# Four slots instead of two for the scattered output rows of two layers, and another order of SyncE's transfers in a graph network

### What is the reference?

```python
h = relu(layernorm(x))
x = x + L2(h)   # msg = relu([h[dst], h[src], attr, u] @ W1.T + b1); agg = segment_sum(msg, dst)
                # relu([h, agg, u] @ W2.T + b2)
h = relu(layernorm(x))
x = x + L3(h)   # per edge: scores of q[src] with k[dst] + attr @ Wek, softmax over edges of one src,
                # out = (self_c - segment_sum(a * v, src)) @ Wout + bout
```

### Which lines change?

The tiles `ot` and `out_idx` of the second layer and `o` of the third have four slots, with four `written` semaphores. VectorE, ScalarE and GpSimd run the second layer as a ring of four, where `half` hands the stages with two slots their old slot and count. SyncE's order in the second layer becomes: stores of x3 (lag 5), of h5 (lag 6 instead of 5), of the turned h5 (lag 7), of the attributes (lag 4 instead of 3), and then the loads (lags 1 and 3).

```diff
--- before.py
+++ after.py
@@ -1754,7 +1754,7 @@
             h_turned = sem("l2_h_turned")
             h_copied = sem("l2_h_copied")
             h_turned_stored = sem2("l2_h_turned_stored")
-            written = sem2("l2_written")
+            written = sem4("l2_written")
             encoded = sem("l2_encoded")
             counted = sem("l2_counted")
             taken = sem("l2_taken")
@@ -1769,7 +1769,7 @@
                 onehot_lo = tile("onehot_lo", [P, 2, J, LO], F16)
                 key_row = tile("key_row", [P, 2, ROWS])
                 idx = tile("idx", [P, 2, J], U32)
-                out_idx = tile("out_idx", [P, 2, J], U32)
+                out_idx = tile("out_idx", [P, 4, J], U32)
                 hs = tile("hs", [P, 2, J, D])
                 mask = tile("mask", [P, 2, ROWS + 2], BF16)
                 attr = tile("attr", [P, 2, J, D])
@@ -1785,7 +1785,7 @@
                 h5 = tile("h5", [P, 2, J, D])
                 h5_t = tile("h5_t", [P, 2, ROWS])
                 attr_by_tile = tile("attr_by_tile", [P, 2, ROWS])
-                ot = tile("ot", [P, 2, J, D])
+                ot = tile("ot", [P, 4, J, D])
                 stats = tile("stats", [P, 2, 2, 6])
                 std = tile("std", [P, 2, J])
                 scale = tile("scale", [P, 2, J])
@@ -1820,9 +1820,11 @@
                                 sp.wait_ge(x_done, g - 1)
                             sp.dma_start(x2[:, s, :], block_rows(x2_own, g)).then_inc(x_landed[s], 16)
 
-                        def store(g, k, s, first):
+                        def store_x(g, k, s, first):
                             sp.wait_ge(x_done, g + 1)
                             sp.dma_start(block_rows(x3_table, g), flat(x3[:, s])).then_inc(x_stored[s], 16)
+
+                        def store_h(g, k, s, first):
                             sp.wait_ge(h_done, g + 1)
                             sp.dma_start(block_rows(h5_own, g), flat(h5[:, s])).then_inc(h_stored[s], 16)
 
@@ -1838,7 +1840,7 @@
                             sp.wait_ge(h_copied, g + 1)
                             sp.dma_start(h5_turned_rows[bass.ds(g * P, P), :], h5_t[:, s, :]
                                          ).then_inc(h_turned_stored[s], 16)
-                        ring_loop(sp, NG, 2, [(1, load), (3, load_x), (3, store_attr), (5, store), (7, store_turned)])
+                        ring_loop(sp, NG, 2, [(5, store_x), (6, store_h), (7, store_turned), (4, store_attr), (1, load), (3, load_x)])
                         all_landed(sp, attr_stored, NG)
                         all_landed(sp, tiled_stored, NG)
                         all_landed(sp, h_turned_stored, NG)
@@ -1861,9 +1863,9 @@
                             for j in range(J):
                                 pool.indirect_dma_start(out, bass.IndirectOffsetOnAxis(ap=out_idx[:, s, j:j + 1], axis=0),
                                                         ot[:, s, j, :], None).then_inc(written[s], 16)
-                        ring_loop(pool, NG, 2, [(1, fetch), (6, write)])
+                        ring_loop(pool, NG, 4, [(1, half(fetch)), (6, write)])
                         for n, sm in enumerate(written):
-                            pool.wait_ge(sm, 16 * J * uses(NG, 2, n))
+                            pool.wait_ge(sm, 16 * J * uses(NG, 4, n))
 
                     @block.vector
                     def _(dve):
@@ -1906,19 +1908,20 @@
 
                         def factors(g, k, s, first):
                             dve.wait_ge(std_ready, g + 1)
-                            if not first:
+                            c = s % 2
+                            if not (first and s < 2):
                                 dve.wait_ge(h_done, g - 1)
-                            dve.reciprocal(scale[:, s, :], std[:, s, :]).then_inc(scale_done, 1)
+                            dve.reciprocal(scale[:, c, :], std[:, c, :]).then_inc(scale_done, 1)
                             dve.wait_ge(scale_done, 2 * g + 1)
-                            dve.tensor_tensor(scale[:, s, :], scale[:, s, :],
+                            dve.tensor_tensor(scale[:, c, :], scale[:, c, :],
                                               is_end[:, bass.ds(g, 1), :].rearrange("p a j -> p (a j)"), ALU.mult
                                               ).then_inc(scale_done, 1)
                             dve.wait_ge(scale_done, 2 * g + 2)
-                            dve.scalar_tensor_tensor(shift[:, s, :], means(stats[:, s]), -1.0, scale[:, s, :], ALU.mult,
+                            dve.scalar_tensor_tensor(shift[:, c, :], means(stats[:, c]), -1.0, scale[:, c, :], ALU.mult,
                                                      ALU.mult).then_inc(shift_ready, 1)
                             if not first:
                                 dve.wait_ge(written[s], 16 * J * k)
-                            dve.tensor_tensor(ot[:, s], x3[:, s], across(rows["L3_gnn_bout"][:, :]), ALU.add
+                            dve.tensor_tensor(ot[:, s], x3[:, c], across(rows["L3_gnn_bout"][:, :]), ALU.add
                                               ).then_inc(o_done, 1)
 
                         def encode(g, k, s, first):
@@ -1932,8 +1935,8 @@
                             dve.wait_ge(row_landed[s], 16 * (k + 1))
                             find_repeats(dve, r, r_q, key_f[:, bass.ds(g * J, J)], key_row[:, s, :], g)
                             dve.tensor_copy(dup[:, bass.ds(g * J, J)], r["dup_cols"][:, :]).then_inc(r_q["dup_taken"], 1)
-                        ring_loop(dve, NG, 2, [(5, factors), (2, encode), (4, add), (3, scan), (2, repeats),
-                                               (2, spread_own)])
+                        ring_loop(dve, NG, 4, [(5, factors), (2, half(encode)), (4, half(add)), (3, half(scan)),
+                                               (2, half(repeats)), (2, half(spread_own))])
 
                     @block.scalar
                     def _(act):
@@ -1992,8 +1995,9 @@
                                 act.wait_ge(h_turned, g - 1)
                             norm_apply(act, h5[:, s], x3[:, s], scale[:, s, :], shift[:, s, :]).then_inc(h_done, 1)
 
-                        ring_loop(act, NG, 2, [(2, copy_turned), (3, message), (5, out_index), (5, normalise), (4, root),
-                                               (0, index), (6, copy_own), (2, tile_attr)])
+                        ring_loop(act, NG, 4, [(2, half(copy_turned)), (3, half(message)), (5, out_index),
+                                               (5, half(normalise)), (4, half(root)), (0, half(index)),
+                                               (6, half(copy_own)), (2, half(tile_attr))])
                         act.wait_ge(counted, NG)
                         act.activation(hist[:, :], psum[6][0:HI, 0:LO], ACT.Copy).then_inc(taken, 1)
 
@@ -2517,7 +2521,7 @@
             o_mm = sem("l3_o_mm")
             x_biased = sem("l3_x_biased")
             o_done = sem("l3_o_done")
-            written = sem2("l3_written")
+            written = sem4("l3_written")
 
             with ExitStack() as phase:
                 def tile(name, shape, dt=F32):
@@ -2528,7 +2532,7 @@
                 mask = tile("mask", [P, 2, ROWS], BF16)
                 msg = tile("msg", [P, 2, J, D])
                 sums = tile("sums", [P, 2, ROWS])
-                o = tile("o", [P, 2, J, D])
+                o = tile("o", [P, 4, J, D])
 
                 with nc.Block() as block:
                     @block.sync
@@ -2550,7 +2554,7 @@
 
                         def load_row(g, k, s, first):
                             if not first:
-                                wait_on_sync(sp, written[s % 2], 16 * J * (2 * k + s // 2 - 1))
+                                wait_on_sync(sp, written[s], 16 * J * k)
                             sp.dma_start(row[:, s, :], add_rows[bass.ds(g * ROWS, ROWS), :]
                                          .rearrange("(p j) c -> p (j c)", j=J)).then_inc(row_landed[s], 16)
                         ring_loop(sp, NG, 4, [(0, load), (1, load_row)])
@@ -2562,10 +2566,10 @@
                             wait_on_pool(pool, o_done, g + 1)
                             for j in range(J):
                                 pool.indirect_dma_start(out, bass.IndirectOffsetOnAxis(ap=row[:, s, j:j + 1], axis=0),
-                                                        o[:, s % 2, j, :], None).then_inc(written[s % 2], 16)
+                                                        o[:, s, j, :], None).then_inc(written[s], 16)
                         ring_loop(pool, NG, 4, [(3, write)])
                         for n, sm in enumerate(written):
-                            pool.wait_ge(sm, 16 * J * uses(NG, 2, n))
+                            pool.wait_ge(sm, 16 * J * uses(NG, 4, n))
 
                     @block.vector
                     def _(dve):
@@ -2601,10 +2605,10 @@
                             dve.tensor_tensor(vx[:, s, :, D:2 * D], vx[:, s, :, D:2 * D],
```

(6 more changed lines are left out.)

### Where does the old version spend its time?

How to read it: one execution, slowest core, us unless ns; L and a number is a source line. 1 busy time by engine, 2 the same in 40 slices (tenths; PEclk the granted TensorE clock), 3 DMA queues, 4 the chain that set the end, 5 groups by cost and what they waited for, 6 DMA issues and landing times. The chain is left out here.

```text
span 3924.7 us, 62015 instructions
## 1 busy us (share of the span) xinstructions
PE 2674.8 (68%) x13260; PEld 2045.0 (52%) x13260; DVE 2789.1 (71%) x6864; ACT 1842.6 (47%) x4372; POOL 2523.8 (64%) x2374
## 2 busy tenths in 40 slices
PE   4666406777767777677777765888886989980564
PEld 1333206666767767455555554666663555550443
DVE  7877507777779999576776785888885677656554
ACT  0444306677646566466666662444443555550000
POOL 0455417777578888566666664777775777760777
PEclk9888758999978888788888887889897999995555
DMA  0787996777679999666666665778774555542654
GB/s 18 197 213 211 169 41 207 221 226 225 205 267 345 342 347 344 217 215 227 228 218 229 223 225 171 263 260 268 256 269 144 166 160 161 160 143 36 169 165 125
DMA packets 719686, 811.83 MB, mean 207 GB/s; under 512 B 239080, under 2 KB 434078, under 8 KB 719596
## 3 DMA queue, kind: packets, MB, share of 16 engines
q1 hardware_dynamic: 625292, 660.32, 56.0%
q0 software_dynamic: 69056, 150.30, 12.3%
q10 hardware_dynamic: 25248, 0.20, 0.7%
HBM read 440.93 MB, written 395.29 MB: 213 GB/s over the span
## 5 line engine op out<-in xcount | busy, mean ns | idle before, releaser
L236 POOL DMA_INDIRECT l_hs<-h_table,l_idx x392 | 392.3, 1001 | 339.3 <-ACT l_idx L1557 166.5
L2564 POOL DMA_INDIRECT out<-l_o,l_row x196 | 215.9, 1101 | 163.2 <-DVE l_o L2607 106.1
L584 POOL DMA_INDIRECT sorted_edges<-sort_edge_in,sort_place_u x196 | 193.6, 988 | 179.1 <-DMA sort_edge_in<-edge_rows 109.7
L236 POOL DMA_INDIRECT c_xs<-x_table,c_idx_a x196 | 185.1, 945 | 156.2 <-ACT c_idx_b L958 96.8
L1862 POOL DMA_INDIRECT out<-l_ot,l_out_idx x196 | 221.0, 1128 | 67.6 <-issue 57.6
L236 POOL DMA_INDIRECT c_ys<-y_table,c_idx x196 | 202.2, 1032 | 81.8 <-issue 46.5
L236 POOL DMA_INDIRECT sc_xs<-x_table,sc_idx x196 | 202.9, 1035 | 73.9 <-issue 56.3
L2164 POOL DMA_INDIRECT by_source<-sc_line,sc_place_u x196 | 203.8, 1040 | 66.0 <-issue 63.6
L1311 PE MATMUL bank<-w_L_gnn_W2l,c_sums 128*128 128x128 f32 x392 | 134.5, 441 | 132.6 <-DVE c_sums L1188 132.6
L236 POOL DMA_INDIRECT c_xd<-x_table,c_idx_b x196 | 185.9, 949 | 59.8 <-issue 58.8
L446 DVE CUSTOM_DVE_ANT_0 sc_picked<-bank,sc_onehot_lo 128x392 f32<-128x392 f32 x196 | 109.6, 566 | 135.3 <-PE bank L474 130.3
(11 more groups left out here) (346 smaller groups left out, 9432.5 us busy)
## 6 DMA issues: line engine op xcount, KB each, us to landing
c_xn<-x SPq DMA_DIRECT2D x196, 256.0 KB, 5.7
x_table<-l_x SPq DMA_DIRECT2D x147, 256.0 KB, 2.0
x_table<-x SPq DMA_DIRECT2D x49, 512.0 KB
y_table<-c_yn SPq DMA_DIRECT2D x98, 256.0 KB
c_yn<-y_table SPq DMA_DIRECT2D x98, 256.0 KB
h_table<-c_hn SPq DMA_DIRECT2D x98, 256.0 KB
x_bare<-c_xhn SPq DMA_DIRECT2D x98, 256.0 KB
l_xn<-x_bare SPq DMA_DIRECT2D x98, 256.0 KB, 2.8
```

The source lines that it names most:

```text
L236: pool.indirect_dma_start(into[:, s, j, :], None, table_ap, bass.IndirectOffsetOnAxis(ap=idx[:, s, j:j + 1], axis=0)).then_inc(done, 16)
L584: pool.indirect_dma_start(sorted_edges, bass.IndirectOffsetOnAxis(ap=place_u[:, s, a:a + 1], axis=0), edge_in[:, s, a, :], None).then_inc( ...
L2564: pool.indirect_dma_start(out, bass.IndirectOffsetOnAxis(ap=row[:, s, j:j + 1], axis=0), o[:, s % 2, j, :], None).then_inc(written[s % 2], 16)
```

### What were the times without the change?

| | |
|---|---|
| median of 3 runs | 3923.27 us (3922.13 to 3923.67) |
| profiled execution, its own time | 3926.37 us |
| its span | 3924.7 us |
| DVE busy | 2789.1 us (71%) |
| PE busy | 2674.8 us (68%) |
| POOL busy | 2523.8 us (64%) |
| ACT busy | 1842.6 us (47%) |
| scatters of the second layer, start of first and last | 2436.7 and 2968.9 us |
| scatters of the third layer begin | 3638.03 us |

### What was expected?

The prediction took GpSimd to set the pace where the change acts. From 3923 us it took 11 us for the third layer and 5 us for the second, giving 3907 us, 8 times in 10 between 3886 and 3928.

### What happened to the run time?

Change in run time: -0.49%.

The changed kernel takes 3904.84 us (median of 7 runs, 3899.80 to 3912.02) against 3923.27 us before (7 runs, 3918.47 to 3924.92): a ratio of 0.9951, 95% interval 0.9939 to 0.9964, so about 18 us or 0.5% faster. The profiled execution took 3904.84 us, its span is 3903.2 us.

The account below looks back on a forecast made before the run.

Parts of the forecast that it names:

- GpSimd sets the pace in both layers, and VectorE's waits on scatters lie off the path: Second and third layers: GpSimd bounds; VectorE's removed scatter waits, 33.6 and 88.5 us, do not count toward the time.
- The third layer gives 11 us, through the length of the scatters and not through waits: Third layer: of 28 us in lengthened scatters and 4.5 us of GpSimd waits, 11 us were expected back.
- VectorE's lead over the scatters: Third layer: four slots were to give VectorE two groups more of lead, so that scatters hold it later.
- The second layer gives 5 us, because the gathers hold VectorE at another phase: Second layer: scatter excess 33 us; VectorE held by gathers instead, at another phase; 5 us expected back, waits included.
- The earlier stores help VectorE alone and cost nothing: Row stores: VectorE's waits on them, shortened by the earlier stores, lie off the path; no cost was counted.
- The way to slower: Second layer: one more operation per group long by 0.5 us, 25 us; third returns only 5; 3943 us; slower 0.13.

### Why the total was right, and which step of it was wrong

The kernel became 18 us faster (3904.84 against 3923.27 us, ratio 0.9951, interval 0.9939 to 0.9964); the forecast was 3907 us in a range of 3886 to 3928. The third layer's term came out by its own mechanism, the second layer's by luck.

**Main cause.** About two thirds of the net gain come from the third layer, where GpSimd (POOL) is occupied from the first scatter to the last. That stretch shrank from 276.6 to 264.0 us. The kernel with the third layer's four slots alone ran at a ratio of 0.9968 (0.9958 to 0.9978), 12 us less. No work went away. With two slots VectorE waited in 29 of 49 groups for a scatter to land, and so began its two operations with both operands in SBUF just where GpSimd began the next scatter, which then took up to 1.48 us instead of 0.96. With four slots VectorE itself never waits for a scatter and meets the start of one less often: the scatters over 1.2 us fell from 59 to 35 of 196, and the time above 0.96 us from 27.7 to 17.4 us. The rest of the gain is the second layer's, 6.4 us, which is what is left of larger opposite effects.

**GpSimd sets the pace in both layers, and VectorE's waits on scatters lie off the path.** For the third layer this was right. GpSimd's idle time there, above the 0.30 us between any two scatters, is 3.2 us before and 0.9 after; VectorE's 88.5 us of waits vanished and the stretch became only 12.6 us shorter. For the second layer it was right only in part. GpSimd is nearly full there too: over the 43 groups that follow its first scatter it is idle, above 0.30 us, for 7.9 of 488 us in the changed kernel. But the first gather of a group begins 0.8 to 2.0 us after ScalarE's list of indices in 48 of the 49 groups, and that distance does not grow, as it would if ScalarE ran ahead of a slower GpSimd. And the layer lost 20 us when one lag in SyncE's list of stores was changed, with every instruction of GpSimd as before. So ScalarE, VectorE and TensorE share in the pace of the second layer. They wait for one another in a ring: TensorE 88.4 us for VectorE's scan, VectorE 68.0 us for ScalarE's messages, ScalarE 242.3 us for TensorE's turned rows; how much each side is worth there, no run separates.

**The third layer gives 11 us, through the length of the scatters and not through waits.** Right in size and mechanism: 12.6 us in the trace, of which 10.3 are shorter scatters. All 59 scatters over 1.2 us in the kernel before began while VectorE ran an operation with both operands in SBUF, and none of the 125 that began at other times was that long. That VectorE's operation makes the scatter long is shown by taking one away: with VectorE's addition of the bias to an SBUF tile left out of the kernel before, and nothing else touched, the long scatters (over 1.2 us) fell from 59 to 12, the stretch from 276.6 to 254.9 us, and the kernel ran at 0.9931 (0.9906 to 0.9955). A scatter that began beside an addition with its operand in PSUM took 0.97 us. The Trainium skill says in "GPSIMD Engine Reference", section "Specifications", that GpSimd's SBUF interfaces are shared with VectorE and that it contends with VectorE's instructions that have two SBUF inputs. The trace agrees: 1.48 us for a scatter beside such an instruction, 0.97 beside one with a PSUM input. One detail came out smaller than said: VectorE's lead over the scatters grew from mostly 2.3 to 3.5 us to 7.3 to 10.3 us, about one group of 5.4 us and not two. It is still held by the scatters at second hand, since SyncE loads the row numbers of a later group, and what stands behind them in its queue, only once a scatter has landed (91.8 us of waits after, none before).

**The second layer gives 5 us, because the gathers hold VectorE at another phase.** The size came out (6.4 us), the reason did not, so that part of the total was luck. VectorE was not held by the gathers (after the first groups, ScalarE takes up a group's turned rows 10.6 us or more after its last gather), but by ScalarE's messages (68.0 us in 45 groups, 6.0 us before), and the time of GpSimd's gathers and scatters above their undisturbed lengths stayed at 52.2 us in sum. Only 2.5 us were gained up to the end of the last scatter; the other 3.9 are a shorter closing of the layer, which the prediction did not have. Behind the 2.5 us stand opposite effects, each larger. The layer's four slots alone shorten it from 588.3 to 573.7 us and the kernel to a ratio of 0.9948 (0.9929 to 0.9967); SyncE's new order alone lengthens it to 597.2 us, ratio 1.0026 (1.0014 to 1.0038). The term of the slots, 5 us, was a third of the 14.5 us that they give alone.

**The earlier stores help VectorE alone and cost nothing.** This step failed. VectorE's 31.3 us of waits on the stores of x3 did go. But the new order issues the attribute stores at lag 4 instead of 3, while the tile that they read keeps two slots. ScalarE then waits 27.7 us for them to land, its messages and lists of indices come later, and through them VectorE's scan and GpSimd's gathers. (The waits for the messages are not the store's alone: with the old lag 49.3 of the 68.0 us remain.) With the lag put back to 3 and the order kept, ScalarE's wait vanished and the order by itself turned from a loss (1.0026) into a gain (0.9978, 0.9966 to 0.9990). In the full change the old lag brings the second layer from 582 to 562 us and the kernel to a ratio of 0.9892 (0.9877 to 0.9907). So the earlier stores seem to be worth something, the more so once the slots are there: with the slots alone VectorE waits 55.0 us for those stores and the layer takes 573.7 us, with the order at the old lag added it takes 561.8. The kernels with the old lag ran on another chip, and each length of the layer is that of one execution. But with its code unchanged the second layer took 588.2 to 588.7 us in three executions, and the third layer with two slots 274.1 to 280.7 us in three traces and 276.7 in the one from the other chip, so the 20 us are hardly the chip's.

**The way to slower** (a bad phase in the second layer, 25 us) did not occur as a net loss. The length of the scatters there does move with the timing of the other engines: between the two lags in the full change the same 196 scatters differ by 13.7 us in sum (222.3 and 208.6 us).

What stays open is why the second layer ends 3.9 us sooner with four slots. From the end of the last scatter to the next phase GpSimd is idle for 9.07 to 9.08 us in every kernel with two slots and for 5.16 us in every kernel with four. The difference lies in one place: the DRAIN with which GpSimd's sequencer closes the phase takes 6.59 us in all five kernels with two slots there and 2.67 us in all three with four. In the third layer it goes the other way, 6.92 us with two slots and 7.58 with four. What makes a DRAIN longer or shorter, no run explains; it is most of the 6.4 us of the second layer in the change.

### What carries over to other kernels?

Where GpSimd's indirect transfers set the pace, ask not only what they wait for but what they run beside: a slot more on their source can let VectorE leave a phase at which group after group pays, though its own waits are off the path. When a list of stages is reordered, look at each lag by itself: a store moved one step later needs a slot more in the tile it reads, or its wait comes back through the engine that writes the tile. A small net result can be two large opposite parts, so time them apart.

### What did the runs show of the hardware?

- A scatter that begins during a VectorE operation on two SBUF operands seems to do most of its work only once that operation has ended. In the kernel before, such an operation ended at 3702.41 + 0.68 = 3703.09 us and the scatter at 3702.52 + 1.41 = 3703.93 us, 0.84 us later; over all eight traces each of the 376 scatters of the third layer that took over 1.2 us ended 0.82 to 0.85 us behind such an operation. One that began in the last 0.1 us of it, or 0.02 us ahead of it, took 0.96 us.
- A store of 256 KB issued by SyncE landed 4.9 us after its issue in the median (4.4 to 6.3 us) for the turned attributes in the kernel before. A step of the second layer takes about 11.5 us there (492.6 us for 43 groups), so the landing takes up nearly half a step, and a store issued one step later can come too late for a tile of two slots.
- Executions on two chips differ in phases whose code is the same: with SyncE's new order alone the second layer began at 2387.3 us on the first, and with one lag of that layer changed at 2408.3 us on the second, 21 us later.
- The DRAIN that closes a phase on GpSimd is not small: for the second layer it took 6.59 us in each of five kernels and 2.67 us in each of three, in other phases 4.0 to 15.2 us.
